# Running expert counts added on VectorE instead of by fp32 identity products on TensorE, with two one-element copies left out

## What was changed

Both identity products with `run_base` are dropped; `ro` then holds the counts of the block alone. VectorE adds: `place_of` writes base + earlier count to a new tile `placing`, `run_of` adds the block's counts to the base in place, behind a wait for `placed`, and `hot_pos_of` reads `placing` instead of PSUM. TensorE no longer waits for `run_ready` ahead of the products, and wherever its turn lists named `hot_posed` with `run_ready`, they name `placed` with it. In the layer norms 2 and 3 (n of 1 and 2), `bn_aggr` has no copy in front of it any more, but a wait on a semaphore that was set long before.

```diff
+        placing = sb("placing", [P, E])
...
             def ln_mean_var(b, p, n):
 
+                if n in (1, 2):
+                    dve.wait_ge(setup_z, 1)
                 wait(dve, ln_stats[n], b + 1)
                 wait(dve, ln_rstd[n], b - 1)
-                carry(n)
+                if n not in (1, 2):
+                    carry(n)
                 v.bn_aggr(mv[:, n, p, :], bn6[:, n, :]).then_inc(ln_mv[n], 1)
...
+            def place_of(b, p):
+
+                wait(dve, pos_psum, b + 1)
+                wait(dve, run_ready, b)
+                wait(dve, hot_posed, b)
+                v.tensor_tensor(placing[:, :], run_base[:, :], ro[:, 2 * P:2 * P + E], ALU.add).then_inc(placed, 1)
+
+            def run_of(b, p):
+                wait(dve, placed, b + 1)
+                v.tensor_tensor(run_base[:, :], run_base[:, :], ro[:, 2 * P + E:2 * P + 2 * E], ALU.add).then_inc(run_ready, 1)
+
             def hot_pos_of(b, p):
-                wait(dve, pos_psum, b + 1)
+                wait(dve, placed, b + 1)
                 wait(dve, put_ready, b)
-                v.scalar_tensor_tensor(out=hot_pos[:, :], in0=ro[:, 2 * P:2 * P + E], scalar=1.0, in1=hot16[:, p, :],
+                v.scalar_tensor_tensor(out=hot_pos[:, :], in0=placing[:, :], scalar=1.0, in1=hot16[:, p, :],
                                        op0=ALU.mult, op1=ALU.mult, accum_out=put_f[:, :]).then_inc(hot_posed, 1)
-
-            def run_of(b, p):
-                wait(dve, pos_psum, b + 1)
-                v.tensor_copy(run_base[:, :], ro[:, 2 * P + E:2 * P + 2 * E]).then_inc(run_ready, 1)
...
+                at(i, p, 11, place_of)
+                at(i, p, 11, run_of)
                 at(i, p, 11, hot_pos_of)
-                at(i, p, 11, run_of)
...
             def positions(b, p, now, *before):
 
                 wait(pe, hot_ready, b + 1)
-                wait(pe, run_ready, b)
-                turn(pe, b, now, *before)
-                for n, before_in in enumerate((earlier, ones16)):
-                    cols = ro[:, 2 * P + n * E:2 * P + (n + 1) * E]
-                    t.matmul(cols, before_in[:, :], hot16[:, p, :], start=True, stop=False)
-                    last = t.matmul(cols, id32[:, :], run_base[:, :], start=False, stop=True)
-                last.then_inc(pos_psum, 1)
+                turn(pe, b, now, *before)
+                t.matmul(ro[:, 2 * P:2 * P + E], earlier[:, :], hot16[:, p, :], start=True, stop=True)
+                t.matmul(ro[:, 2 * P + E:2 * P + 2 * E], ones16[:, :], hot16[:, p, :], start=True,
+                         stop=True).then_inc(pos_psum, 1)
```

More of the change, by code:

```diff
@@ L246, in decoder_layer @@
         marked = sem("marked"); mark_topped = sem("mark_topped"); hot_ready = sem("hot_ready")
-        pos_psum = sem("pos_psum"); hot_posed = sem("hot_posed"); put_ready = sem("put_ready"); run_ready = sem("run_ready")
+        pos_psum = sem("pos_psum"); hot_posed = sem("hot_posed"); placed = sem("placed"); put_ready = sem("put_ready"); run_ready = sem("run_ready")
         token_ready = sem("token_ready")
@@ L1329, in step @@
                 at(i, p, 6, nmT_of, 0, ((nmT_ready[1], -2),), ((qkT_ready, 1),), ((qkT2_ready, -2),), ((nmT_ready[0], 0),))
-                at(i, p, 11, router, ((xT_ready[2], 1),), ((q2_ready, 4),), ((xT_ready[1], 4),), ((resid_done[0], 4),), ((sh_added, 0),), ((hot_posed, -1), (run_ready, -1)), ((resid_done[1], 1),), ((logits_ready, 0),))
+                at(i, p, 11, router, ((xT_ready[2], 1),), ((q2_ready, 4),), ((xT_ready[1], 4),), ((resid_done[0], 4),), ((sh_added, 0),), ((placed, -1), (run_ready, -1)), ((resid_done[1], 1),), ((logits_ready, 0),))
                 at(i, p, 11, shared_gate, 1, ((smax_done[0][0], 6),), ((sexp_done[0][0], 5),), ((sexp_done[1][0], 2),), ((smax_done[1][1], 3),), ((sh_hid, 0),))
                 early(i, 11, busy_scores, 1, ((smax_done[0][0], 6),), ((sexp_done[0][0], 5),), ((sexp_done[1][0], 2),), ((smax_done[1][1], 3),), ((sh_hid, 0),))
-                at(i, p, 10, project_out, 1, ((logits_ready, 0),), ((xT_ready[2], 0),), ((q2_ready, 3),), ((xT_ready[1], 3),), ((resid_done[0], 3),), ((sh_added, -1),), ((hot_posed, -2), (run_ready, -2)), ((resid_done[1], 0),))
+                at(i, p, 10, project_out, 1, ((logits_ready, 0),), ((xT_ready[2], 0),), ((q2_ready, 3),), ((xT_ready[1], 3),), ((resid_done[0], 3),), ((sh_added, -1),), ((placed, -2), (run_ready, -2)), ((resid_done[1], 0),))
                 at(i, p, 8, stacks2, ((nmT_ready[0], 3),), ((nmT_ready[1], 0),), ((qkT_ready, 3),), ((qkT2_ready, 0),))
@@ L1336, in step @@
                 at(i, p, 4, xT_of, 0, ((val_ready, 0),), ((val2_ready, -3),), ((ctxT_ready, -3),), ((xT_ready[0], 0),))
-                at(i, p, 12, positions, ((resid_done[1], 3),), ((logits_ready, 2),), ((xT_ready[2], 2),), ((q2_ready, 5),), ((xT_ready[1], 5),), ((resid_done[0], 5),), ((sh_added, 1),), ((hot_posed, 0), (run_ready, 0)))
+                at(i, p, 12, positions, ((resid_done[1], 3),), ((logits_ready, 2),), ((xT_ready[2], 2),), ((q2_ready, 5),), ((xT_ready[1], 5),), ((resid_done[0], 5),), ((sh_added, 1),), ((placed, 0), (run_ready, 0)))
                 at(i, p, 9, cross_for_exp, 1, 0, ((smax_done[0][1], 4),), ((sexp_done[0][1], 3),), ((smax_done[1][0], 1),), ((sexp_done[1][1], 0),))
@@ L1340, in step @@
                 at(i, p, 7, ctxT_of, ((xT_ready[0], 4),), ((val_ready, 3),), ((val2_ready, 0),), ((ctxT_ready, 0),))
-                at(i, p, 11, shared_down, ((hot_posed, 0), (run_ready, 0)), ((resid_done[1], 2),), ((logits_ready, 1),), ((xT_ready[2], 1),), ((q2_ready, 4),), ((xT_ready[1], 4),), ((resid_done[0], 4),), ((sh_added, 0),))
-                early(i, 11, busy_rows, ((hot_posed, 0), (run_ready, 0)), ((resid_done[1], 2),), ((logits_ready, 1),), ((xT_ready[2], 1),), ((q2_ready, 4),), ((xT_ready[1], 4),), ((resid_done[0], 4),), ((sh_added, 0),))
+                at(i, p, 11, shared_down, ((placed, 0), (run_ready, 0)), ((resid_done[1], 2),), ((logits_ready, 1),), ((xT_ready[2], 1),), ((q2_ready, 4),), ((xT_ready[1], 4),), ((resid_done[0], 4),), ((sh_added, 0),))
+                early(i, 11, busy_rows, ((placed, 0), (run_ready, 0)), ((resid_done[1], 2),), ((logits_ready, 1),), ((xT_ready[2], 1),), ((q2_ready, 4),), ((xT_ready[1], 4),), ((resid_done[0], 4),), ((sh_added, 0),))
                 at(i, p, 9, cross_for_exp, 0, 1, ((smax_done[1][1], 2),), ((sh_hid, -1),), ((smax_done[0][0], 4),), ((sexp_done[0][0], 3),), ((sexp_done[1][0], 0),))
@@ L1345, in step @@
                 at(i, p, 5, stacks, ((qkT2_ready, -2),), ((nmT_ready[0], 0),), ((nmT_ready[1], -3),), ((qkT_ready, 0),))
-                at(i, p, 7, project_out, 0, ((sh_added, -3),), ((hot_posed, -4), (run_ready, -4)), ((resid_done[1], -2),), ((logits_ready, -3),), ((xT_ready[2], -3),), ((q2_ready, 0),), ((xT_ready[1], 0),), ((resid_done[0], 0),))
+                at(i, p, 7, project_out, 0, ((sh_added, -3),), ((placed, -4), (run_ready, -4)), ((resid_done[1], -2),), ((logits_ready, -3),), ((xT_ready[2], -3),), ((q2_ready, 0),), ((xT_ready[1], 0),), ((resid_done[0], 0),))
                 at(i, p, 7, project_kv2, ((ctxT_ready, 1),), ((xT_ready[0], 4),), ((val_ready, 3),), ((val2_ready, 0),))
@@ L1350, in step @@
                           self_exp, 6, 1, 0, (((smax_done[1][0], -1),), ((sexp_done[1][1], -2),), ((smax_done[0][1], 1),), ((sexp_done[0][1], 0),)))
-                at(i, p, 7, xT_of, 1, ((resid_done[0], 1),), ((sh_added, -3),), ((hot_posed, -4), (run_ready, -4)), ((resid_done[1], -2),), ((logits_ready, -3),), ((xT_ready[2], -3),), ((q2_ready, 0),), ((xT_ready[1], 0),))
+                at(i, p, 7, xT_of, 1, ((resid_done[0], 1),), ((sh_added, -3),), ((placed, -4), (run_ready, -4)), ((resid_done[1], -2),), ((logits_ready, -3),), ((xT_ready[2], -3),), ((q2_ready, 0),), ((xT_ready[1], 0),))
                 at(i, p, 9, values, 1, ((o_turned[0], 3),), ((o_turned[1], 0),))
                 at(i, p, 5, self_for_max, 1, 0, ((sexp_done[0][1], 0),), ((smax_done[1][0], -2),), ((sexp_done[1][1], -3),), ((smax_done[0][1], 0),))
-                at(i, p, 7, project_q2, ((xT_ready[1], 1),), ((resid_done[0], 1),), ((sh_added, -3),), ((hot_posed, -4), (run_ready, -4)), ((resid_done[1], -2),), ((logits_ready, -3),), ((xT_ready[2], -3),), ((q2_ready, 0),))
+                at(i, p, 7, project_q2, ((xT_ready[1], 1),), ((resid_done[0], 1),), ((sh_added, -3),), ((placed, -4), (run_ready, -4)), ((resid_done[1], -2),), ((logits_ready, -3),), ((xT_ready[2], -3),), ((q2_ready, 0),))
                 at(i, p, 8, nmT_of, 1, ((qkT_ready, 4),), ((qkT2_ready, 1),), ((nmT_ready[0], 3),), ((nmT_ready[1], 0),))
@@ L1357, in step @@
                 at(i, p, 6, values, 0, ((o_turned[1], -2),), ((o_turned[0], 0),))
-                at(i, p, 10, xT_of, 2, ((q2_ready, 4),), ((xT_ready[1], 4),), ((resid_done[0], 4),), ((sh_added, 0),), ((hot_posed, -1), (run_ready, -1)), ((resid_done[1], 1),), ((logits_ready, 0),), ((xT_ready[2], 0),))
```

(1 more changed line is left out.)

## What the kernel has to compute

```python
x = x + self_attention(layernorm(x))
x = x + cross_attention(layernorm(x), ctx)
n = layernorm(x)
probs = softmax(n @ router_w)                     # 8 columns, 7 experts with weights
top1_val, top1_idx = top_k(probs, 2)[first]
routed = sum over e of (top1_idx == e) * ((n @ up_w[e]) * silu(n @ gate_w[e])) @ down_w[e]
shared = ((n @ shared_up_w) * silu(n @ shared_gate_w)) @ shared_down_w
x = x + 2.0 * top1_val * routed + shared
```

## Baseline

| | before |
|---|---|
| median of 3 runs | 1100.85 us (1100.02 to 1102.12) |
| profiled execution, its own time | 1102.25 us |
| span of that profile | 1100.2 us, mean granted TensorE clock 0.985 |
| TensorE products (PE) busy | 1043.1 us, 95% |
| TensorE weight loads (PEld) busy | 889.7 us, 81% |
| VectorE (DVE) busy | 859.1 us, 78% |
| ScalarE (ACT) busy | 731.3 us, 66% |
| GpSimd (POOL) busy | 628.3 us, 57% |
| chain that ended last | PE 89%, issue 2%, POOL 2%, DVE 1%, ACT 1% |

### One profiled run, no edit

How to read it: one execution, slowest core, us unless ns; L and a number is a source line. 1 busy time by engine, 2 the same in 40 slices (tenths; PEclk the granted TensorE clock), 3 DMA queues, 4 the chain that set the end, 5 groups by cost and what they waited for, 6 DMA issues and landing times.

```text
span 1100.2 us, 50361 instructions
## 1 busy us (share of the span) xinstructions
PE 1043.1 (95%) x16352; PEld 889.7 (81%) x16353; DVE 859.1 (78%) x2853; ACT 731.3 (66%) x1557; POOL 628.3 (57%) x1488
## 2 busy tenths in 40 slices
PE   2789999999999999999999999999999879999996
PEld 2567888888888888888888888888887879999995
DVE  3368888888888888888888888888886547777774
ACT  0367777777777777777777777777776235555552
POOL 0345676666667666676666766667654314444443
PEclk9899999999999999999999999999999989999998
DMA  5132111111110000100001010111100132222220
GB/s 102 40 99 73 57 33 34 26 25 25 26 34 24 25 25 26 34 24 25 25 26 33 26 25 25 25 34 26 28 24 25 31 87 63 74 70 69 70 68 5
DMA packets 66668, 44.50 MB, mean 40 GB/s; under 512 B 24135, under 2 KB 61451, under 8 KB 66592
## 3 DMA queue, kind: packets, MB, share of 16 engines
q1 hardware_dynamic: 55424, 30.35, 10.7%
q0 software_dynamic: 5312, 12.18, 3.3%
q10 hardware_dynamic: 5856, 0.99, 0.6%
HBM read 23.96 MB, written 18.29 MB: 38 GB/s over the span
## 4 chain that ended last, share of the span: by engine, by line
PE 89%; issue 2%; POOL 2%; DVE 1%; ACT 1%; DMA 0%; SPq 0%; POOLq 0%; DVEq 0%; ACTq 0%
PE pv L1190 11%; PE scores L1077 6%; PE scores L1374 6%; PE scores L1232 6%; PE scores L1379 6%; PE ro L1391 6%; PE scores L1239 5%; PE ro L1247 5%; PE st L1302 5%; PE pj L1213 4%; PE scores L1111 4%; PE ro L1207 3%; PE ro L1199 3%; PE scores L1103 3%; PE ro L1287 3%; PE scores L1085 2%
## 5 line engine op out<-in xcount | busy, mean ns | idle before, releaser
L992 ACT ACTIVATE arena<-scores 128x1024 f32<-128x1024 f32 (+1 forms) x256 | 261.9, 1023 | 55.5 <-PE scores L1111 49.2
L669 DVE TENSOR_REDUCE arena<-scores 128x8 f16<-128x1024 f32 (+1 forms) x256 | 254.5, 995 | 25.1 <-PE scores L1085 15.1
L914 ACT ACTIVATE arena<-st 128x128 f16<-128x128 f16 (+2 forms) x256 | 155.0, 605 | 23.7 <-PE st L1324 14.1
L1190 PE MATMUL pv<-arena 128*32 128x128 f32 (+1 forms) x4096 | 139.8, 277 | 0.3 <-ACT arena L992 0.3
L449 POOL TENSOR_TENSOR arena<-arena,neg_half 128x1 f32<-128x1 f32 x192 | 107.4, 559 | 28.8 <-POOL arena L440 10.5
L1190 PEld LDWEIGHTS pv<-arena 128*32 128x32 f32 (+1 forms) x4096 | 105.0, 110 | 15.1 <-ACT arena L992 0.8
L914 ACT ACTIVATE arena<-arena 128x512 f16<-128x512 f32 (+2 forms) x192 | 92.5, 482 | 2.8 <-DVE arena L710 1.4
L676 DVE STREAM_TRANSPOSE arena<-pv 128x256 f32<-128x256 f32 x128 | 57.0, 445 | 47.7 <-PE pv L1190 47.7
L550 POOL DMA_INDIRECT out_dram<-x_tile x70 | 69.4, 991 | 39.1 <-POOL carried L549 26.7
L1077 PEld LDWEIGHTS scores<-causal 32*128 32x128 bf16 x2048 | 47.1, 92 | 54.2 <-issue 52.8
L440 POOL TENSOR_TENSOR arena<-arena,eps 128x1 f32<-128x1 f32 x192 | 36.4, 189 | 81.1 <-DVE arena L651 81.1
(11 more groups left out here) (175 smaller groups left out, 2802.9 us busy)
## 6 DMA issues: line engine op xcount, KB each, us to landing
x_tile<-xs SPq DMA_DIRECT2D x70, 129.0 KB, 2.1
arena<-arena SPq DMA_DIRECT2D x512, 4.0 KB
arena<-in_x_dram SPq DMA_DIRECT2D x64, 64.0 KB, 2.3
out_dram<-pay SPq DMA_DIRECT2D x64, 64.0 KB, 2.2
arena<-in_ctx_dram SPq DMA_DIRECT2D x64, 38.5 KB
w_gate<-in_L_ffn_gate_w_dram SPq DMA_DIRECT2D x7, 256.0 KB, 2.8
w_up<-in_L_ffn_up_w_dram SPq DMA_DIRECT2D x7, 256.0 KB, 3.0
w_down<-in_L_ffn_down_w_dram SPq DMA_DIRECT2D x7, 256.0 KB, 3.5
```

Source lines behind the costliest of these rows:

```text
L669: v.tensor_reduce(nmax[:, n, :].rearrange("p (m r s) -> p r m s", r=2, s=SLOT)[:, u, :, 0:HG], pair(s)[:, :, 0:HG * keys].rearrange("p m ( ...
L914: return a.activation(to, of, ACT.Copy)
L992: a.activation(e32[0:rows, 2 * n + u, :], scores[0:rows, 1024 * s:1024 * (s + 1)], ACT.Exp).then_inc(sexp_done[n][u], 1)
L1190: last = t.matmul(pv[SLOT * j:SLOT * (j + 1), 0:2 * P].rearrange("p (c a y) -> p a c y", a=2, y=SLOT)[:, a], vals[0:rows, p, at0:at0 + SLO ...
```

## Forecast, written ahead of the run

TensorE was taken to set the pace (89% of the chain). 0.36 us saved per block, less 0.02 to 0.04 given back, made 64 x 0.33 = 21 us: 1100.85 - 21 = about 1080 us, range 1073 to 1092.

## On the chip

New time over old: 1.0025, so close to no change.

| | before | changed |
|---|---|---|
| median of 36 runs | 1102.31 us (1099.99 to 1105.99) | 1105.32 us (1101.10 to 1109.23) |
| ratio | | 1.0025, 95% interval 1.0017 to 1.0033 |
| span of the profile | 1100.2 us | 1104.9 us |
| TensorE products busy | 1043.1 us | 1016.3 us |

The change makes the kernel 3 us slower, where 21 us less were forecast. The page of the changed kernel: busy times, and the chain that ended last.

A forecast was written before the change was run, and what follows sets the result against it.

The forecast's parts named there:

- the term of the sum that rests on it: Per-block pipeline on TensorE: dropping the identity passes saves 0.47 - 0.1 = about 0.36 us per block, 64 x 0.36 = 23 us.
- The size of the removed work: TensorE, first identity pair to next product: 0.47 us, less about 0.1 us for the count products kept, about 0.36 us per block.
- The delay on VectorE: VectorE's additions, the second waiting for the first: estimated 0.2 us of delay at that place per block.
- the row maximum's wait of 0.18 us: VectorE's cross row maximum waited 0.18 us for TensorE; with the shared-expert addition's 0.28 us, almost exactly consumed after the change.
- The dropped copies: Two carrier copies go from VectorE, each 0.06 us of its order, 0.12 us together.
- The worst case named: Dependent additions ahead of the row maximum delay 0.6 us per block, VectorE sets the period: about 1104 us; slower by over 0.2%: 0.04.

## Looking back

### Why the prediction was wrong

**What it said and what came.** It forecast 1080 us (1073 to 1092), 21 us less than 1100.85. Measured were 1105.32 against 1102.31 us, a ratio of 1.0025 (1.0017 to 1.0033).

**The main cause.** VectorE's product that writes `hidT` reads the score bank pair that TensorE overwrites with the second score product behind the identity products, so that score product waits for it. From the start of the shared up product, which feeds `hidT`, to that score product it takes 2.06 us before and 2.05 us after the change: the chain up product, `hidT`, score product sets this time, and the identity products lay beside it. The list of who waited for the `hidT` product shows it: TensorE's score product once for 0.5 us before, 61 times for 27.5 us after. TensorE's time fell by 26.8 us and its standing time rose by about as much (27.0 us).

**The experiments that show it.** With the identity products put back (on zeros) and all else changed, the kernel took 1104.91 us (ratio 1.0031): they are free. With the `hidT` product cut to a quarter of its columns (0.29 us instead of 0.69), the kernel before took 1091.13 us and the changed one 1078.59 us: once the wait is short, the change is worth 12.5 us (and is still held by what is left of the wait, 0.21 us a block), and with the wait in full it is worth nothing.

**The step that failed.** "All its pieces are TensorE's. So TensorE time removed there should come off the end, once per block, unless another engine takes over." The first sentence was read rightly; the second does not follow, and the term of the sum that rests on it, 0.36 us a block or 23 us in all, came out as nothing: the block period went from 12.524 to 12.538 us. A chain followed back through the engine that came last says nothing of how close the runner-up was. Here the runner-up was not close but ahead: with `hidT` short, the second score product starts 0.25 us behind the first, in the kernel before it was 0.41. A wait of 0.16 us a block was already there, booked as TensorE's time because the start of the product before was so near.

**Where it could have been seen.** In the kernel before, at a step of the start where no positions are computed yet, the chain of waits showed the bare wait:

```profile
99.03 0.70 DVE hidT L779
99.73 0.14 issue
99.86 0.32 PE scores L1103 x8
```

In the loop, in the timeline of VectorE,

```profile
512.00 0.69 DVE L779 TENSOR_TENSOR hidT<-half_hid,scores 128x512 f32<-128x512 f32 x1 [0.29 <-PE scores L1239]
```

the `hidT` product ran from 512.00 to 512.69 us; with the same 0.14 us behind it the score product could not start before 512.83, and 512.83 is when it started. The turn list of that score product names `sh_hid`. The prediction followed VectorE's waits for TensorE and did not go through the turn lists of the TensorE pieces right behind the removed ones.

**What was right.** The size of the removed work (0.36 us a block forecast on the chain; found were 0.42 us of busy time, and 0.45 us less from the start of the shared up product to that of the first score product, 1.65 before and 1.20 after). The delay on VectorE: from the start of the `hidT` product to the transpose behind the additions 0.77 us before (499.45 to 500.22) and 1.02 us after (501.32 to 502.34), 0.25 us where 0.2 was estimated. It ate the row maximum's wait of 0.18 us, as forecast. The dropped copies were put at 0.06 us each by the row at 501.45, which is a copy ahead of another instruction and stays in the changed kernel; one that goes, at 502.28, also took 0.06 us to the next start, so the figure stands. The worst case named, VectorE setting the period by those additions, did not occur in the loop; what set it there is the hand-over through another piece of VectorE's, ahead of them.

**The small loss of 3 us.** It belongs to VectorE's part, as the run with the products put back is as slow. The additions cost and the dropped copies give back: with the copies put back the changed kernel took 1109.23 us (ratio 1.0065). In the loop the period rose by 0.014 us, 0.8 us over 56 blocks. In the last blocks the pipeline runs empty and the token rows stand on one serial chain, where the two dependent additions lengthen the step from 8.63 to 8.91 us. The whole stretch from the 51st of the 64 shared up products to the first product of the token tiles took 166.6 us before (723.66 to 890.25) and 168.1 us with the identity products put back (724.36 to 892.49), both with the clock in full until well after the last of these steps: 1.5 us more. Loop and end together make 2.3 of the 3 us. With the last 8 blocks counted in the old way the ratio was 1.0013 (0.9996 to 1.0029), which fits and does not settle it.

The same stretch took 169.3 us in the profile of the changed kernel (725.80 to 895.09), and the 1.2 us on top are mostly the clock of TensorE. Over 870 to 880 us the granted clock was 0.83 on average, so for part of that stretch at the lower level of 1.2 GHz, where the kernel before had the full 2.4 GHz through the same blocks. Busy time of PE, PEld, DVE, ACT and POOL and granted clock (the last but two figures), before,

```profile
866.00:876.00 10.00, 7.22 (x63) 6.92 (x63) 3.83 (x20) 1.92 (x7) 3.63 (x9) 1.00 0.07 22
```

and after

```profile
870.00:880.00 10.00, 6.89 (x48) 6.70 (x48) 3.17 (x16) 1.93 (x7) 2.55 (x9) 0.83 0.06 21
```

The shared gate product on the chain took 1.01 us before and 1.60 us here:

```profile
870.33 1.01 PE scores L1232 x8
```

```profile
873.45 1.60 PE scores L1244 x8
```

and the whole step took 9.93 us (867.53 to 877.46), where the one ahead of it took 8.91: 1.0 us for the low clock. In the 10 us ahead of these stretches TensorE was busy for 8.34 us in the changed kernel and 9.00 us in the kernel before, but with the last 8 blocks in the old form it had been busy for 9.07 us (860 to 870) and the clock over 870 to 880 was 0.83 too, so these figures do not tell what brings the low clock on. Nor does the clock make the 3 us of the medians: of the runs whose mean granted clock was 0.988, the seven of the changed kernel took 1103.5 us on average and the seven of the kernel before, run beside the experiments, 1100.6 us. How the remaining 0.7 us arise is open.

**How to read for it.** In the Trainium skill, the page "Perfetto Trace Analysis", section "Optimization Strategy", says to find the gaps on the engine in question and the semaphore that each waits on, and adds that it may also make sense to check the source code. On the changed kernel that leads straight to the cause, as the 61 waits show. On the kernel before the search for gaps finds nothing, because the identity products filled this one; there the source and the awaited end (512.69 us) had to be read.

### What to carry to other kernels

Before counting on work taken from the busiest engine, list for each piece behind it which semaphores it waits for and when they were raised; the gain ends at the latest of them, however full the engine looks. A good test is to put free work in the place of what was removed: if the time stays, the work was filler. Small dependent instructions that nearly vanish in a full pipeline still count where it drains.

### What the runs showed of the hardware that was not expected

A product that starts right as the one before ends can have been waiting: the matmuls of the second score product came 0.25 us behind the first when free and 0.41 us behind it in the kernel before, with no idle time shown. And time filled ahead of a wait need not be won: a transpose moved there from behind it shortened the wait from 0.44 to 0.16 us, but the time from the awaited product to the third group behind it only went from 1.41 to 1.39 us, and the block period from 12.538 to 12.512 us. Low clock shows in a product's length: the eight products of the shared gate took 1.01 us of the chain at the full clock and 1.60 us where it fell to the lower level on the way.
